# Cross-attention with the row maxima carried in a spare column of the queries

**Profiler page.** How to read it: one execution, slowest core, us unless ns; L and a number is a source line. 1 busy time by engine, 2 the same in 40 slices (tenths; PEclk the granted TensorE clock), 3 DMA queues, 4 the chain that set the end, 5 groups by cost and what they waited for, 6 DMA issues and landing times.

```text
span 579.6 us, 10979 instructions
## 1 busy us (share of the span) xinstructions
PE 477.7 (82%) x3850; PEld 385.9 (67%) x3850; DVE 424.9 (73%) x1150; ACT 298.9 (52%) x693; POOL 144.6 (25%) x135
## 2 busy tenths in 40 slices
PE   1699989899598886695996996899678988999687
PEld 1377767667476765474774775777577777887676
DVE  7486765666965888878778778787488898884644
ACT  1566866767642223654654664675445726538230
POOL 5100100000620031233033033010262633634500
PEclk9889999999787978597897897899888999999898
DMA  6400000000000000000000000000000000000000
GB/s 197 165 2 20 1 17 4 2 18 0 1 1 2 1 14 6 0 2 19 1 2 19 3 0 0 0 1 1 2 1 0 1 2 18 2 2 17 1 17 21
DMA packets 6090, 8.41 MB, mean 15 GB/s; under 512 B 2081, under 2 KB 3745, under 8 KB 5921
## 3 DMA queue, kind: packets, MB, share of 16 engines
q1 hardware_dynamic: 6048, 7.87, 4.1%
HBM read 6.82 MB, written 1.05 MB: 14 GB/s over the span
## 4 chain that ended last, share of the span: by engine, by line
PE 42%; DVE 31%; issue 15%; ACT 6%; POOL 4%; DVEq 0%; POOLq 0%; ACTq 0%
PE bank L699 5%; PE bank L671 4%; PE bank L710 4%; PE bank L867 4%; PE bank L686 3%; DVE negm L1260 3%; DVE XH L1143 3%; PE bank L696 3%; PE bank L719 2%; DVE TH L1556 2%; DVE QK L1154 2%; PE bank L811 2%; PE bank L813 2%; PE bank L812 2%; DVE wide L1440 2%
## 5 line engine op out<-in xcount | busy, mean ns | idle before, releaser
L1260 DVE TENSOR_REDUCE negm<-bank 128x4 bf16<-128x512 f32 x128 | 87.3, 687 | 26.9 <-PE bank L686 25.6
L970 ACT ACTIVATE P<-bank 128x512 f32<-128x512 f32 x128 | 76.6, 598 | 57.9 <-PE bank L699 54.9
L699 PE MATMUL bank<-QT,KD 128*128 128x128 f32 x512 | 85.8, 292 | 0.0
L686 PE MATMUL bank<-KD,QT 128*128 128x512 f32 x128 | 68.1, 538 | 18.4 <-DVE QT L1170 11.1
L699 PEld LDWEIGHTS bank<-QT,KD 128*128 128x128 f32 x512 | 71.0, 201 | 0.0
L710 PE MATMUL bank<-P,V 128*32 128x128 f32 x1024 | 56.1, 292 | 0.4
L696 PE MATMUL bank<-MT,sel 128*128 128x128 bf16 x512 | 52.5, 227 | 0.0
L671 PE MATMUL bank<-ident,QK 128*128 128x128 f32 x256 | 43.6, 327 | 10.3 <-issue 5.0
L811 PE MATMUL bank<-wqkv_hi,QK 128*128 128x384 f32 x128 | 48.8, 381 | 3.5 <-DVE wide L1438 3.1
L671 PEld LDWEIGHTS bank<-ident,QK 128*128 128x128 f32 x256 | 37.2, 172 | 13.9 <-DVE QK L1154 7.2
L812 PE MATMUL bank<-wqkv_lo,QK 128*128 128x384 f32 x128 | 45.5, 355 | 0.0
(11 more groups left out here) (196 smaller groups left out, 1034.4 us busy)
## 6 DMA issues: line engine op xcount, KB each, us to landing
CT<-ctx_dram SPq DMA_DIRECT2D x8, 256.0 KB, 3.1
wide<-wqkv_dram SPq DMA_DIRECT2D x1, 1536.0 KB, 6.6
X<-x_dram SPq DMA_DIRECT2D x4, 256.0 KB, 5.3
out_dram<-X SPq DMA_DIRECT2D x4, 256.0 KB, 2.0
wmo<-wmo_dram SPq DMA_DIRECT2D x1, 512.0 KB, 7.0
wkv<-wkv_dram SPq DMA_DIRECT2D x2, 128.0 KB, 3.2
w_int<-wg_dram SPq DMA_DIRECT2D x1, 192.0 KB, 5.4
w_int<-wu_dram SPq DMA_DIRECT2D x1, 192.0 KB, 5.1
```

The source lines that it names most:

```text
L686: nc.tensor.matmul(bank[S_BANK[n % 2]][:], QT[:, s, t, :], KD[:, s, t].rearrange("p j k -> p (j k)"), start=True, stop=True).then_inc(L.s_ ...
L699: i = nc.tensor.matmul(dst[:, j * S:(j + 1) * S], KD[:, s, t, j, :], QT[:, s, t, :], start=False, stop=True, skip_group_check=True)
L970: nc.scalar.activation(P[:, n % PRING, :], bank[ST_BANK[n % 2]][:], ACT.Exp, scale=SCORE_SCALE)\
L1260: V_.tensor_reduce(negm[:, s, 4 * t:4 * t + 4], bank[S_BANK[n % 2]][:].rearrange("p (j k) -> p j k", j=4), AX, ALU.max, negate=True).then_ ...
```

**Old kernel.**

- median of 3 runs: 583.28 us (580.65 to 585.38)
- profiled execution, its own time: 581.42 us
- its span: 579.6 us
- mean granted TensorE clock: 0.906
- TensorE busy: 477.7 us (82%)
- TensorE weight loads: 385.9 us (67%)
- VectorE busy: 424.9 us (73%)
- ScalarE busy: 298.9 us (52%)
- GpSimd busy: 144.6 us (25%)
- chain of waits: TensorE 42%, VectorE 31%, issue 15%, ScalarE 6%, GpSimd 4%
- 90 to 120 us (layer 0): TensorE 27.83, VectorE 19.75, ScalarE 21.60 us busy, clock 1.00

**Reference program.**

```python
def _L0_xattn_ref(query, key, value, Wq, Wk, Wv, Wo):
    q = (query @ Wq.T).reshape(B, T, H, D).transpose(0, 2, 1, 3)
    k = (key @ Wk.T).reshape(B, T, H, D).transpose(0, 2, 1, 3)
    v = (value @ Wv.T).reshape(B, T, H, D).transpose(0, 2, 1, 3)
    att = jnp.einsum('bhqd,bhkd->bhqk', q, k) * scale
    att = jax.nn.softmax(att, axis=-1)
    y = jnp.einsum('bhqk,bhkd->bhqd', att, v)
    return y.transpose(0, 2, 1, 3).reshape(B, T, C) @ Wo.T
# L1: the same, with biases, a layer norm of each head of q and k, and rotary positions on q
x = x + _L0_xattn_ref(_layernorm(x), ctx, ctx, ...)
x = x + _L0_ffn_ref(_layernorm(x), ...)      # gated FFN, 128 -> 384 -> 128
x = x + _L1_xattn_ref(_layernorm(x), ctx, ctx, ...)
x = x + _L1_ffn_ref(_layernorm(x), ...)      # 16 gated experts, then causal attention
```

**Modification.** The parts of a query head become high, high, low and a free one, those of a key head high, low, high and a free one. The free part holds zeros, but for its first column: 1 in the keys and, once known, the negated maximum in the queries. VectorE writes the maxima there. The queries of a sequence are then transposed a second time, through bank `SIDE[0]`, and copied by ScalarE into `QT`, so that the transposed scores come out with the maximum subtracted. The bf16 matmuls, the selector and the stream transposes are gone. GpSimd clears the column before the next group's queries are turned. The products with the values are issued every second iteration, for two units. In layer 0 the projections move to later iterations.

```diff
-        def parts(s, w, lo):
-            v = QK4[:, s, w].rearrange("p h (a b) d -> p h a b d", a=2)
-            return (v[:, :, lo, :, :] if w == 0 else v[:, :, :, lo, :]).bitcast(F32R)
+        MAX_ROW = 3
+        def hi_parts(s, w):
+            return QK4[:, s, w, :, 0:2 + w:1 + w, :].bitcast(F32R)
+        def lo_part(s, w):
+            return QK4[:, s, w, :, 2 - w, :].bitcast(F32R)
...
             for n in range(UNITS if has_next else UNITS + TILES + LAG):
-                if (n + 2) % TILES == 0 and of(n + 2):
-                    group, unit = of(n + 2)
-                    step_mt(group, unit // TILES)
                 step_scores(of(n + AHEAD), of(n))
...
                     (step_o, step_on, step_out, step_add)[phase](group, unit // TILES)
+                if (n + 2) % TILES == 0 and of(n + 2):
+                    group, unit = of(n + 2)
+                    step_qm(group, unit // TILES)
...
-        WHEN = ({"stats": 0, "var": 0, "xh": 1, "xt": 3, "project": (3, 4, 5, 6), "lo": (3, 4, 5, 7),
-                 "turn": (7, 10, 14, 17), "move1": (7, 11, 14, 17), "move2": (8, 12, 15, 18)},
+        WHEN = ({"stats": 0, "var": 0, "xh": 1, "xt": 3, "project": (3, 5, 7, 12), "lo": (3, 5, 8, 13),
+                 "turn": (8, 10, 14, 17), "move1": (8, 11, 14, 17), "move2": (9, 11, 15, 18)},
...
 # GpSimd
+            def clear_max(L, g, s):
+                pool.wait_ge(L.qm_ps, GROUP * (g - 1) + s + 1)
+                nc.gpsimd.tensor_tensor(QK4[:, s, 0, :, MAX_ROW, 0].bitcast(F32R), mhalf[:, 0:H], mhalf[:, 0:H], ALU.subtract).then_inc(L.q_clear, 1)
...
 # TensorE, turn(s)
                         if s == 0:
-                            wait_taken(GROUP * g + GROUP)
+                            wait_taken(GROUP * g + (3 if layer == 0 else 4))
+                            qm_moved(GROUP * g - 1)
                         else:
                             pe.wait_ge(L.q_sb, GROUP * g + s)
                             k_moved(GROUP * g + s)
+                        if s == 1:
+                            qm_moved(GROUP * g)
+                        if s == (2 if layer == 0 else 3):
+                            qm_moved(GROUP * g + 1)
+                        if s == 2 and layer == 0:
+                            wait_taken(GROUP * g + 4)
...
                         if t == 0:
-                            pe.wait_ge(L.mt_sb, GROUP * g + s + 1)
-                        for j in range(4):
-                            nc.tensor.matmul(dst[:, j * S:(j + 1) * S], sel[:, 4 * t + j, :], MT[:, s, :],
-                                             start=(j == 0), stop=False, skip_group_check=True)
+                            pe.wait_ge(L.qm_sb, GROUP * g + s + 1)
                         for j in range(4):
                             i = nc.tensor.matmul(dst[:, j * S:(j + 1) * S], KD[:, s, t, j, :], QT[:, s, t, :],
-                                                 start=False, stop=True, skip_group_check=True)
+                                                 start=True, stop=True)
                         i.then_inc(L.st_ps, 1)
-                def step_pv(g, n):
-                    s, t = divmod(n, TILES)
-                    pe.wait_ge(L.exp_done, UNITS * g + n + 1)
+                def step_qm(g, s):
+                    pe.wait_ge(L.max_done, UNITS * g + TILES * (s + 1))
+                    if s == 0:
+                        pe.wait_ge(L.q_sb, GROUP * g + (2 if layer == 0 else 3))
+                    elif s == 1:
+                        pe.wait_ge(L.q_sb, GROUP * g + 4)
+                    elif isinstance(g, int) and g == GROUPS - 1:
+                        qm_moved(GROUP * g + s)
+                    elif s == 2:
+                        wait_taken(GROUP * (g + 1) + (1 if layer == 0 else 3))
+                    else:
+                        pe.wait_ge(L.q_sb, GROUP * (g + 1) + 1)
+                    for t in range(TILES):
+                        i = nc.tensor.transpose(bank[SIDE[0]][:, t * S:(t + 1) * S], heads_block(s, 0, t), ident[:])
+                    i.then_inc(L.qm_ps, 1)
+
+                def step_pv(g, last):
+                    if last % 2 == 0:
+                        return
...
+                    pe.wait_ge(L.exp_done, UNITS * g + last + 1)
+                    for n in (last - 1, last):
+                        t = n % TILES
+                        for j in range(4):
+                            i = nc.tensor.matmul(bank[O_BANK][32 * j:32 * j + 32, t * S:(t + 1) * S], V[:, s, 4 * t + j, :],
+                                                 P[:, n % PRING, j * S:(j + 1) * S], start=True, stop=True,
+                                                 tile_position=(0, 32 * j))
+                        i.then_inc(L.pv_done, 1)
...
 # ScalarE
+                def step_qm(g, s):
+                    act.wait_ge(L.qm_ps, GROUP * g + s + 1)
+                    nc.scalar.copy(QT[:, s].rearrange("p t q -> p (t q)"), bank[SIDE[0]][:]).then_inc(L.qm_sb, 1)
...
 # VectorE
-                    i = V_.tensor_tensor(parts(s, w, 1), twice(src[w]), QK4[:, s, w, :, 0:1, :].broadcast_to([128, H, 2, D]),
-                                         ALU.subtract)
+                    i = V_.tensor_tensor(lo_part(s, w), src[w].rearrange("p (h d) -> p h d", d=D), QK4[:, s, w, :, 0, :], ALU.subtract)
...
-                        V_.tensor_reduce(negm[:, s, 4 * t:4 * t + 4], bank[S_BANK[n % 2]][:].rearrange("p (j k) -> p j k", j=4),
+                        V_.tensor_reduce(QK4[:, s, 0, 4 * t:4 * t + 4, MAX_ROW, 0].bitcast(F32R), bank[S_BANK[n % 2]][:].rearrange("p (j k) -> p j k", j=4),
                                          AX, ALU.max, negate=True).then_inc(L.max_done, 1)
-                def step_mt(g, s):
-                    dve.wait_ge(L.max_done, UNITS * g + TILES * (s + 1))
-                    wait(dve, L.st_ps, UNITS * g + TILES * (s - GROUP + 1))
-                    for i in range(4):
-                        r = slice(32 * i, 32 * i + 32)
-                        last = V_.transpose(MT[r, s, r], negm[r, s, :])
-                    last.then_inc(L.mt_sb, 1)
```

More of the change, by code:

```diff
@@ L73, in build @@
         ident = sb("ident", [128, 128])
-        rows_of = sb("rows_of", [128, H])
-        sel = sb("sel", [128, H, 128], BF16)
         causal = sb("causal", [128, 128])
@@ L118, in build @@
         V = sb("V", [128, GROUP, H, 32])
-        negm = sb("negm", [128, GROUP, 32], BF16)
-        MT = sb("MT", [128, GROUP, S], BF16)
         P = sb("P", [128, PRING, 4 * S])
@@ L181, in build @@
         const_in = sem("const_in")
-        selectors = sem("selectors")
         w0_in, wf_in, w1_in, wm_in = (sem(n) for n in ("w0_in", "wf_in", "w1_in", "wm_in"))
@@ L219, in __init__ @@
                 self.max_done = sem(f"{layer}_max_done")
-                self.mt_sb = sem(f"{layer}_mt_sb")
+                self.qm_ps = sem(f"{layer}_qm_ps")
+                self.qm_sb = sem(f"{layer}_qm_sb")
+                self.q_clear = sem(f"{layer}_q_clear")
                 self.st_ps = sem(f"{layer}_st_ps")
@@ L312, in _ @@
             load_x(0)
-            for dst, n in ((ident, "ident"), (rows_of, "rows_of")):
-                sp.dma_start(dst[:], a[n]).then_inc(const_in, 16)
+            sp.dma_start(ident[:], a["ident"]).then_inc(const_in, 16)
             for dst, n in ((wq[0], "wq0"), (wkv[0], "wkv0"), (wo[0], "wo0")):
@@ L343, in _, with heads_block @@
             sp.wait_ge(stored, 16 * GROUPS)
-        def parts(s, w, lo):
-            v = QK4[:, s, w].rearrange("p h (a b) d -> p h a b d", a=2)
-            return (v[:, :, lo, :, :] if w == 0 else v[:, :, :, lo, :]).bitcast(F32R)
+        MAX_ROW = 3
[3 more added lines that the diff above has]
+            return QK4[:, s, w, :, 2 - w, :].bitcast(F32R)
+        def heads_block(s, w, t):
+            return QK4[:, s, w, 4 * t:4 * t + 4].rearrange("p h a d -> p (h a d)")
         def k_block(s, j):
@@ L361, in wait, with skip, core @@
                 engine.wait_ge(semaphore, value)
-        def core(g, step_scores, step_mt, step_pv, step_o, step_on, step_out, step_add, side):
+        def skip(*_):
+            pass
+        def core(g, step_scores, step_pv, step_o, step_on, step_out, step_add, step_qm, side):
             has_prev = not isinstance(g, int) or g > 0
@@ L414, in side_steps, with first_steps @@
             return side
-        def first_steps(layer, prepare, done=(), step_scores=None, step_mt=None):
+        def first_steps(layer, prepare, done=(), step_scores=skip, step_qm=skip):
             side = side_steps(layer, -1, lambda g: {n: f for n, f in prepare(g).items() if n not in done})
@@ L421, in first_steps @@
                 ahead = n + AHEAD - UNITS
-                if ahead >= 0 and step_scores:
-                    if (n + 2) % TILES == 0 and n + 2 >= UNITS:
-                        step_mt(0, 0)
+                if ahead >= 0:
                     step_scores((0, ahead), None)
+                if n + 2 == UNITS:
+                    step_qm(0, 0)
```

(96 more changed lines are left out.)

**Predicted.** TensorE and VectorE were taken to alternate as the limit, TensorE in layer 0. TensorE's 27 + 9 - 16 - 8 = 12 us plus VectorE's 6 gave 18 us: 583 becomes 565 us, between 550 and 583.

**Effect.** The edit cost 5.0% of the run time.

The changed kernel takes 612.29 us (median of 4 runs, 608.23 to 614.95) against 583.09 us before (580.65 to 585.38). The ratio is 1.0495, with a 95% interval of 1.0419 to 1.0572: slower by 5%. The profiled execution's span is 609.0 us.

The account below looks back on a forecast made before the run.

Parts of the forecast that it names:

- Removing the four bf16 matmuls ahead of each transposed score tile: TensorE, both attention stages: these matmuls hold it for 0.21 us, 128 times; removing them saves 27 us.
- The products with the values issued for two units at a time: TensorE: the 0.20 us gap before the next weight load occurs half as often; up to 13 us, 9 counted.
- The second transposes: TensorE: four added query transposes for each of 32 sequence steps, 0.43 to 0.58 us each step; cost 14 to 18 us.
- The stalls: TensorE idles for ScalarE's copy and two hand-overs when turns need the same bank: 0.9 us, some nine times, 8 us.
- The clock: TensorE's granted clock: 1.00 in layer 0, 0.83 in layer 1; the 565 us sum holds no term for a fall.
- the rival: Stalls on the shared bank drop layer 0's clock from 1.00 to 0.83, some 20 us more, 588 us; chance of slower 0.12.
- VectorE's shorter work: VectorE loses 26 us of stream transposes and half the low parts' width; 6 us counts where it ends last in layer 1.

**Why the prediction was wrong.**

Forecast was 565 us, 18 us faster; measured was 29 us slower.

**The main cause.** TensorE was made to wait on ScalarE's copies at new places, and behind these waits its granted clock fell to half more often; its time at half clock rose from 109 to 181 us. One wait came from the turn of a group's first sequence in layer 0, moved one iteration later while the scores that need it stayed: 2.51 us where it had been 0.27. The other came from the second transposes of the queries, which share a bank with the turn (the first transposes of q and k) right behind them: 0.87 us each. Two edits that take no work away, the turns moved one iteration off the second transposes and the key copies of layer 0 shared with VectorE and issued earlier, brought the kernel from a ratio of 1.0495 to 1.0117: 3.8 of the 4.95 points (interval of the latter 1.0069 to 1.0165). Each alone left TensorE's idle time as it was (140.2 us against 139.3) and took 13 us off its busy time. This accounts for layer 0 above all: its attention was 16.0 us longer than before, and is 3.2 us shorter with both edits. Layer 1's was 14.9 us longer, and 8.6 us of that stay.

The sum of the profile: TensorE's busy time fell by 8.0 us and its idle time rose by 37.4 us, 29.4 us in all. The saved work alone, at full clock, would have taken 45 us off the busy time and the second transposes put at most 12 us back (0.38 us x 32, from the start of four to the next matmul), 33 us net. So about 25 us of it, an estimate, was given back as slower work.

**Removing the four bf16 matmuls ahead of each transposed score tile, forecast 27 us.** Right, and too small: 0.21 us went, and the matmuls behind them became 0.08 us shorter too, 37 us for 128 units at full clock.

**The products with the values issued for two units at a time, forecast 9 us.** At full clock a pair holds TensorE 0.57 us instead of 2 x 0.35, or 8 us in all. The mechanism is right, but as the only edit it measured a ratio of 0.9991 (0.9964 to 1.0019): layer 0 gained 3.8 us and layer 1 gave back 0.9. A gap of 0.20 us ahead of the next weight load, once behind every unit's products, now stands behind every second unit's. The Trainium skill's page TensorEngine Tiling, Key Properties, says that a change of tiling mode drains TensorE; the trace agrees in that two units share one gap.

**The second transposes, forecast to cost 14 to 18 us.** Too large: 11 to 12 us at full clock (0.35 to 0.38 us for four).

**The stalls, forecast 8 us: the step that failed.** The wait for ScalarE's copy behind the second transposes, where the next turn needs their bank, was sized rightly, 0.87 to 1.02 us in place of 0.9. But it was the only new wait in the sum, and TensorE's idle time rose by 37.4 us. The diff also moved the first turn from iteration 7 to 8 and the second half of its key copies from 8 to 9, and left the score tile that needs them at iteration 10; the sum holds nothing for it. Put alone into the kernel before, that entry made three holes of 2.3 to 2.4 us and a ratio of 1.0184 (1.0105 to 1.0262), about 10 us. Over the whole kernel score tiles and projections waited 15.4 us for key copies; before, score tiles waited 4.4.

**The clock.** The forecast held the clock, and its fall in layer 0 from 1.00 to 0.83 through the new stalls was named as the rival, with 20 us more and 588 us in all (565 and 20 are 585). It was the rival that came. For layer 0 it was close: the mean clock of its attention fell to 0.83 (24 to 180 us), from 0.93 (24 to 165 us), and it took 16.0 us longer. What the rival lacked is layer 1, which lost clock as well (0.86 over 236 to 395 us before, 0.77 over 253 to 427 us after) and 14.9 us. The Trainium skill's page TensorE: Matmul & The Clock Gate, Terms, prices time at the low clock at one minus the clock's share; by this rule, as an estimate, the 72 us more at half clock cost 36 us. The busy time accounts for some 25, where TensorE isn't busy all of that time.

**VectorE's shorter work, forecast to save 6 us in layer 1.** No gain shows. VectorE lost 33.1 us of work and gained 50.5 us of waiting ahead of its maxima, nearly all of it for score tiles: here its relief became idle time.

What stays open: with both edits the kernel is still 1.2% slower than before, with layer 0 3.2 us shorter and layer 1 8.6 us longer. TensorE's work there shrank and its waits grew; which of the waits matters was not tried. The later projections of layer 0, part of the change, were not put back alone either. They wait 5.3 us for key copies in the changed kernel, so a part of the loss can be theirs. Nor is it shown which hole drops the clock: of three like ones in the kernel with the later turn alone, one did and two didn't, and it fell once without one.

**What to carry to other kernels.**

When a diff saves work on the busiest engine but moves an entry of a static schedule, price the move first: list for every moved step its consumer's iteration and what the copying engine must do in between, in the rows of the profile. Where two uses of a bank follow each other on an engine that works in order, put another iteration's work between them. Waits of 1 to 3 us on TensorE that follow closely should be priced with the slow work behind them. Here that was 0.7 to 1.1 times the idle time added: about 25 us to 37.4 in the changed kernel, and 4.3 to 3.9 with the later turn alone. When such a wait is removed, look at where the next one appears: ahead of the turns the reason changed from the queries' copy to the keys' copies, and the idle total stayed.

**What the runs showed of the hardware.**

- An edit that moves or shortens waits left TensorE's idle total unchanged and shortened its busy time by 13 us with the same matmuls, as the granted clock rose (0.851 to 0.891 and to 0.900).
- Holes of 0.78 us and 0.87 us, 3 us apart, kept the clock at 1.00. A hole of 2.51 us with one of 0.87 us behind it dropped it to half for some 10 us. Holes of 2.3 to 2.5 us without such a second one did nothing in two places (55 and 92 us, later turn alone) and dropped it for 3 to 4 us in four others (132 us there; 61, 98 and 136 us with the turns apart).
- With the bf16 matmuls ahead of them gone, the four f32 score matmuls free TensorE 0.08 us sooner (0.49 instead of 0.57 us). Whether that comes from no longer accumulating onto them or from what now precedes them was not tried.
